# Graph network layer: the second norm moves from the node stage that stores its result to the edge stage that gathers it

## The chip, the cores and the metric

The kernel runs on one core of a Trainium2 chip. The time is the device time of one execution in microseconds (us); of the kernel before there are three runs, and the number compared is their median.

## What is computed

There are 50,000 nodes with 128 features each and 50,000 edges, sorted by destination. The reference, cut to the part that the change touches:

```
h   = relu(layernorm(x))                       # first norm, no gain
z   = (h - mean(h)) * rsqrt(var(h) + 1e-5)     # second norm; its gain and offset are folded into the weights
q   = z[dst] @ Wq ;  k = z[src] @ Wk + e ;  v = z[src] @ Wv + e
a   = softmax over the edges of a node of (q . k) / sqrt(32), 4 heads
out = sum over the edges of a node of a * v
```

After it come a gate, a residual and an MLP per node, and a second message passing whose edges gather from another table. Nothing of that is changed.

## The kernel before

The program is a row of stages with a barrier of all engines between them. Two of them matter here.

**First stage (lines 197 to 568): nodes, up to the second norm.** It runs over 49 groups of 1,024 nodes; in a group each of the 128 partitions holds G = 8 rows of 128 floats. The helper `pipeline` (L68) writes each engine's order of work: at step s an engine does one part of group s, then another part of group s-1 or s-2, and so on. SyncE loads x (L270) into a ring of four slots and stores the result (L284). VectorE (`nodes_a_vector`, L290) takes the moments of x (bn_stats L298, bn_aggr L303, L307) and of h, computes both offsets (L311), and does one row in eight of z (L325) and the copy of the norms to `stats` (L328), which later stages read. GpSimd raises the variances to the power -1/2 (L340). ScalarE (`nodes_a_scalar`, L357) computes h, eight activations of 128x128 a group (L365), and seven of the eight rows of z (L374). z goes to `z_table` in DRAM, one row of 512 bytes a node. Once the groups are through, VectorE, TensorE and the queues go on with weights and edge columns, and the stage ends with a barrier.

**Second stage (lines 574 to 904): edges of the attention.** It also has 49 groups, of 1,024 edges, and each group is worked in four quarters of 256 edges, u = 0 to 3. GpSimd gathers the rows of source and destination (L628), 16 indirect DMAs of 128 rows a group, into two slots `zs` and `zd`; it may run eight quarters ahead of the transposes (L623). TensorE transposes the gathered rows (`turn`, L674, the matmuls of L679), ScalarE copies them out of PSUM (`copy_z`, L757, L760), TensorE projects them to query, key and value (`project`, L682, L688 to L696), ScalarE copies the values (`copy_v`, L765), VectorE makes the scores (L820 to L824), the running maxima (L857 to L861) and the messages (L847), TensorE adds them up (`add_up`, L708, L712), and ScalarE copies the sums (`copy_sums`, L769). SyncE stores them.

Each engine works strictly down its own list, which `half(new, old)` writes out by hand; `new` is the group whose rows are turned and projected, `old` the one before it, whose messages are added up. For ScalarE (L771) the list is: copy of the turned edge attributes (L775), copy_z(new,0), the exponential of old (L781), copy_z(new,1), copy_v(new,0), two small copies of old (L788, L790), copy_z(new,2), copy_v(new,1), copy_sums(old,0), copy_z(new,3), copy_v(new,2), copy_sums(old,1), copy_v(new,3), copy_sums(old,2), copy_sums(old,3). For TensorE (L715):

```
turn_ea(new)  turn(new,0)  transpose alpha(old) L722
turn(new,1)   project(new,0)  count(old,0)  transposes back(old) L730, L731
turn(new,2)   project(new,1)  count(old,1)  add_up(old,0)
turn(new,3)   project(new,2)  count(old,2)  add_up(old,1)
              project(new,3)  count(old,3)  add_up(old,2)  add_up(old,3)
```

So quarter u+1 is turned ahead of the projection of quarter u. `turn` waits for the gathers of its quarter alone (L675) and for its PSUM bank.

Of the kernel before, what the change touches and what calls it, by code (L numbers as in the profile page):

```python
# [29 lines left out]
ALU = mybir.AluOpType  # L30
# [16 lines left out]
DV = D + H  # L47
ROW1 = D + 1
EPS = 1e-5
NEG = -3.0e38  # L50
# [53 lines left out]
def build(nc, x, src, dst, ea, ln1g, ln1b, wq, bq, wk, bk, wv, bv, we, wskip, bskip, wbeta,  # L104
# [23 lines left out]
    through_d = dram("through_d", [TE])  # L128
    z_table = dram("z_table", [N + 1, D])
    rows0 = dram("rows0", [EP + 1, ROW0])  # L130
# [6 lines left out]
    with ExitStack() as top:  # L137
# [59 lines left out]
        with phase() as (ctx, t, s):  # L197
# [52 lines left out]

            WAYS, ZA = 4, 7
            x_sb, h_sb, z_sb = t("xa", [P, WAYS, G, D]), t("ha", [P, 2, G, D]), t("za", [P, 2, G, D])

# [3 lines left out]
            norm = t("norma", [P, 4, 4, G])  # L257
            x_in, z_out = [s(f"xa_in{n}") for n in range(WAYS)], [s(f"za_out{n}") for n in range(2)]
            bn_done, aggr_done, var_ready, rstd_ready, norm_ready = (
                [s(f"a_{name}{n}") for n in range(2)] for name in ("bn_done", "aggr_done", "var_ready", "rstd_ready", "norm_ready"))  # L260
            h_ready, za_ready, zd_ready, stats_kept = s("a_h_ready"), s("a_za_ready"), s("a_zd_ready"), s("a_stats_kept")

            def nodes_a_sync(sp):
                def half(load, old):
                    if load:
                        g, slot, use = load
                        at_least(sp, h_ready, 2 * (g - WAYS + 1))
                        hold(sp, held)
                        rows = x[bass.ds(first_row(g), GR), :].rearrange("(p t) d -> p t d", t=G)
                        sp.dma_start(x_sb[:, slot], rows).then_inc(x_in[slot], 16)  # L270
                        if isinstance(g, int):
                            for to, of in loads[4 * g:4 * g + 4]:
                                sp.dma_start(to, of).then_inc(weights_in, 16)
                    if old:
                        g, slot, use = old
                        if isinstance(g, int) and g == NGN - 1:

                            sp.wait_ge(z_out[(g - 1) % 2], 16 * ((g - 1) // 2 + 1))
# [8 lines left out]
                for n in range(2):  # L287
                    sp.wait_ge(z_out[n], 16 * ((NGN - n + 1) // 2))

            def nodes_a_vector(dve):  # L290
# [23 lines left out]
                def half(new, mid, old):  # L314
                    if new:
                        g, slot, use = new
                        dve.wait_ge(x_in[slot], 16 * (use + 1))
                        moments(g, slot, 0, x_sb[:, slot], lambda k: None)
                    if old:
                        g, slot, use = old  # L320
                        offset(g, slot, 1)
                        dve.wait_ge(norm_ready[1], g + 1)
                        at_least(dve, z_out[slot % 2], 16 * (2 * use + slot // 2))
                        for k in range(ZA, G):
                            last = v.tensor_scalar(z_sb[:, slot % 2, k], h_sb[:, slot % 2, k], norm[:, slot, 2, k:k + 1],  # L325
                                                   norm[:, slot, 3, k:k + 1], ALU.mult, ALU.add)
                        last.then_inc(zd_ready, 1)
                        v.tensor_copy(stats[:, bass.ds(g, 1)].rearrange("p a b c -> p (a b) c"), norm[:, slot]).then_inc(stats_kept, 1)  # L328
                    if mid:
                        g, slot, use = mid  # L330
                        moments(g, slot, 1, h_sb[:, slot % 2], lambda k: dve.wait_ge(h_ready, 2 * g + k // 4 + 1) if k % 4 == 0 else None)
                    if new:
                        offset(new[0], new[1], 0)
                pipeline(dve, NGN, 3, half, WAYS)

            def nodes_a_gpsimd(pool):
                def power(g, slot, which):
                    pool.wait_ge(var_ready[which], g + 1)
                    at_least(pool, stats_kept, g - 3)
                    nc.gpsimd.tensor_tensor(norm[:, slot, 2 * which], var[:, which, slot % 2], half_neg[:, 0:G], ALU.pow).then_inc(rstd_ready[which], 1)  # L340
# [16 lines left out]
            def nodes_a_scalar(act):  # L357
                def half(mid, old):
                    if mid:
                        g, slot, use = mid  # L360
                        act.wait_ge(norm_ready[0], g + 1)
                        at_least(act, zd_ready, g - 1)
                        at_least(act, za_ready, g - 1)
                        for k in range(G):
                            last = nc.scalar.activation(h_sb[:, slot % 2, k], x_sb[:, slot, k], ACT.Relu, bias=norm[:, slot, 1, k:k + 1],  # L365
                                                        scale=norm[:, slot, 0, k:k + 1])
# [12 lines left out]
            block = nc.Block()  # L379
            with block:  # L380
# [16 lines left out]
                def _(act):  # L397
# [10 lines left out]
                    act.dma_start(src_pad[E:EP].rearrange("(a b) -> a b", a=16), pad_z[:, 0:n].bitcast(I32)).then_inc(padded, 16)  # L408
                    act.dma_start(z_table[N:N + 1, :], zrow[:, 0:D]).then_inc(padded, 16)
                    act.dma_start(rows0[EP:EP + 1, :], zrow[:]).then_inc(padded, 16)  # L410
# [163 lines left out]
        with phase() as (ctx, t, s):  # L574
            ps = lambda name: ctx.enter_context(nc.psum_tensor(name, [P, 512], F32))
            zs, zd = t("zs", [P, 2, G, D]), t("zd", [P, 2, G, D])
            at_s, at_d = t("at_s", [P, 2, G], I32), t("at_d", [P, 2, G], I32)
# [25 lines left out]
            same_ready, msg_ready, summed, sums_copied, prod_ready, counted = (s(n) for n in ("same_ready", "msg_ready", "summed", "sums_copied", "prod_ready", "counted"))  # L603
            at_ready, deg_done = s("at_ready"), s("deg_done")
            wea1 = t("wea1", [META, D + DV])
# [5 lines left out]
            with block:  # L611
                @block.gpsimd
                def _(pool):
# [7 lines left out]
                    def gather(g, slot, use, parts):  # L621
                        for u in parts:
# [42 lines left out]
                def _(pe):  # L665
# [8 lines left out]
                    def turn(g, slot, use, u):  # L674
                        pe.wait_ge(gathered[slot][u], 64 * (use + 1))  # L675
                        at_least(pe, z_copied, 4 * g + u - 1)
                        for j, z in enumerate((zs, zd)):
                            for k in range(2):
                                last = t_.transpose(p_tr[u % 2][:, (2 * j + k) * P:(2 * j + k + 1) * P], z[:, slot, 2 * u + k], ident[:])  # L679
                        last.then_inc(turned, 1)  # L680
# [1088 lines left out]
```

## Time and profile before

| | us |
|---|---|
| median of three runs (3493.49 to 3510.53) | 3496.38 |
| the profiled execution, its own time | 3496.37 |
| its span in the trace | 3494.7 |
| busy: TensorE matmul, VectorE, ScalarE, GpSimd | 2244.6, 2275.4, 1733.5, 2311.1 |

The profiled execution takes as long as the median run, so durations from its trace can be set against the median as they are. What lies outside the span is 1.7 us. The first stage with its tail takes up the first 330 us of the span, the second stage what follows, until about 1360 us. In the trace PE is TensorE, PEld its weight loads, DVE VectorE, ACT ScalarE, POOL GpSimd and SP SyncE. A row of the timeline has the start in us from the span's start, the length in us, the engine, the line, the operation with its tiles and the number of instructions merged into it, and in brackets how long the engine had been idle and who released it.

### The profile page before, as it was taken

The numbers are of one execution on the slowest core, as the hardware profiler recorded it, in microseconds if no ns is written. First come the engines' busy times: TensorE is split into PE (matmuls) and PEld (weight loads), VectorE is DVE, ScalarE is ACT, GpSimd is POOL, SyncE is SP. The second block draws the span as 40 slices with busy tenths as digits, with TensorE's granted clock in tenths as the row PEclk, the third lists the DMA queues.
The fourth block names the chain that finished last, engine by engine and source line by source line (L and its number), as shares of the span: only waits on it lengthen the run. The fifth ranks groups of instructions, "written<-read, shape, count | busy, mean of one in ns | idle before, by whom it ended". The sixth has DMA issues, their size and how long they took to land. (4 is left out here: it accounts for less than half of the span.)

```text
span 3494.7 us, 56764 instructions
## 1 busy us (share of the span) xinstructions
PE 2244.6 (64%) x13730; PEld 1809.0 (52%) x13730; DVE 2275.4 (65%) x9173; ACT 1733.5 (50%) x4075; POOL 2311.1 (66%) x2429
## 2 busy tenths in 40 slices
PE   0001777777788785599999999996433443455554
PEld 0001666666677774367666676664333332444444
DVE  8887666666666666588888888884111111687877
ACT  8995233333333332488888888884111112344443
POOL 5554777777777772565556556553777775777776
PEclk9998999999999996799999999997555555555555
DMA  6453233333333331333344444432667664566776
GB/s 207 173 175 103 83 92 97 97 92 92 97 96 92 92 99 52 82 112 114 110 113 110 107 110 111 113 100 78 131 128 131 130 131 101 131 147 147 155 139 132
DMA packets 253888, 401.93 MB, mean 115 GB/s; under 512 B 56515, under 2 KB 165456, under 8 KB 253728
## 3 DMA queue, kind: packets, MB, share of 16 engines
q1 hardware_dynamic: 183670, 265.77, 25.8%
q0 software_dynamic: 63424, 133.57, 19.7%
q10 hardware_dynamic: 6682, 1.46, 0.2%
q14 instruction: 86, 0.70, 0.1%
q8 instruction: 26, 0.43, 0.0%
HBM read 241.74 MB, written 160.29 MB: 115 GB/s over the span
## 5 line engine op out<-in xcount | busy, mean ns | idle before, releaser
L1159 POOL DMA_INDIRECT agg<-rows,at_n x392 | 396.6, 1012 | 149.6 <-issue 116.3
L1656 POOL DMA_INDIRECT aggc<-rows,at_nc x392 | 400.8, 1022 | 113.3 <-issue 104.9
L628 POOL DMA_INDIRECT zs<-z_table,at_s x392 | 382.6, 976 | 112.9 <-issue 102.0
L628 POOL DMA_INDIRECT zd<-z_table,at_d x392 | 374.5, 955 | 119.5 <-issue 104.6
L1481 POOL DMA_INDIRECT h2s<-h_table,at_s x392 | 373.9, 954 | 113.2 <-issue 89.4
L1534 PE MATMUL p_sum<-h2s,same 128*128 128x129 f32 x784 | 202.6, 434 | 314.5 <-DMA h2s<-h_table,at_s 226.2
L1222 PE MATMUL p_f<-z_t,w_t 128*128 128x512 f32 x784 | 377.9, 616 | 15.7 <-ACT act L1294 15.5
L1233 PE MATMUL p_f<-w_t,act 128*128 128x128 f32 x3136 | 383.8, 278 | 0.0
L1233 PEld LDWEIGHTS p_f<-w_t,act 128*128 128x128 f32 x3136 | 361.2, 192 | 22.2 <-issue 22.2
L1534 PEld LDWEIGHTS p_sum<-h2s,same 128*128 128x128 f32 x784 | 172.2, 320 | 344.7 <-issue 290.8
L1521 DVE TENSOR_SCALAR same<-dst_sb,dst_g 128x128 f32<-128x128 uint16 x392 | 83.3, 301 | 403.9 <-DMA dst_sb<-dst 370.0
L1294 ACT ACTIVATE act<-p_f,b_col 128x512 f32<-128x512 f32 x392 | 268.4, 687 | 55.8 <-PE p_f L1222 51.6
L1545 ACT ACTIVATE rows_sb<-p_sum 128x258 f32<-128x258 f32 x196 | 75.8, 387 | 432.6 <-PE p_sum L1534 432.6
L1679 ACT ACTIVATE h2c<-x1c,normc 128x128 f32<-128x128 f32 x392 | 155.9, 480 | 246.2 <-DVE dinv_g L1719 217.2
L765 ACT ACTIVATE v_sb<-p_v 128x264 f32<-128x264 f32 x196 | 76.7, 391 | 364.8 <-PE p_v L696 346.9
L340 POOL TENSOR_TENSOR norma<-vara,half_neg 128x8 f32<-128x8 f32 x98 | 160.5, 1638 | 136.4 <-DVE vara L307 136.4
L1222 PEld LDWEIGHTS p_f<-z_t,w_t 128*128 128x128 f32 x784 | 125.3, 190 | 233.1 <-ACT act L1294 195.7
L820 DVE TENSOR_TENSOR q_sb<-p_qk,bq_row 128x256 f32<-128x256 f32 x196 | 83.1, 424 | 226.2 <-PE p_qk L690 219.9
L1699 PE MATMUL p_mt<-ident,mixed 128*128 128x128 f32 x392 | 91.6, 410 | 215.3 <-DVE mixed L1725 215.3
L1705 PE MATMUL p_w<-wl_t,m_t 128*128 128x128 f32 x784 | 181.2, 425 | 57.7 <-DVE total L1734 57.7
L1705 PEld LDWEIGHTS p_w<-wl_t,m_t 128*128 128x128 f32 x784 | 169.4, 328 | 75.0 <-ACT m_t L1686 75.0
L679 PE MATMUL p_tr<-ident,zs 128*128 128x128 f32 x392 | 86.5, 303 | 188.7 <-DMA zd<-z_table,at_d 188.3
(317 smaller groups left out, 6405.0 us busy)
## 6 DMA issues: line engine op xcount, KB each, us to landing
rows<-rows_sb SPq DMA_DIRECT2D x49, 576.0 KB
h_table<-h2b SPq DMA_DIRECT2D x49, 516.0 KB, 2.9
rows<-rows_sb SPq DMA_DIRECT2D x49, 516.0 KB
xa<-in_x_dram SPq DMA_DIRECT2D x49, 512.0 KB, 3.7
z_table<-za SPq DMA_DIRECT2D x49, 512.0 KB, 2.9
dst_sb<-dst SPq DMA_DIRECT2D x98, 256.0 KB
xb<-in_x_dram SPq DMA_DIRECT2D x49, 512.0 KB, 4.1
x_table<-x1b SPq DMA_DIRECT2D x49, 512.0 KB, 3.2
```

The costliest lines, as they stand in the source:

```text
L340: nc.gpsimd.tensor_tensor(norm[:, slot, 2 * which], var[:, which, slot % 2], half_neg[:, 0:G], ALU.pow).then_inc(rstd_ready[which], 1)
L628: pool.indirect_dma_start(out=to[:, slot, k], out_offset=None, in_=z_table, in_offset=bass.IndirectOffsetOnAxis(ap=at[:, slot, k:k + 1], a ...
L1159: pool.indirect_dma_start(out=agg[:, ring, k], out_offset=None, in_=rows0, in_offset=bass.IndirectOffsetOnAxis(ap=at_n[:, ring, k:k + 1], ...
L1222: t_.matmul(p_f1[c % 2][:, :], w1_t[:, c * P:(c + 1) * P], z2_t[:, q].rearrange("p a b -> p (a b)"), start=True, stop=True).then_inc(S["f1 ...
L1233: last = t_.matmul(p_f2[q][:, k * D:(k + 1) * D], act1[:, q, c, k * P:(k + 1) * P], w2_t[:, c], start=False, stop=(k == 3 and c == 3))
L1294: a.activation(act1[:, q, c], p_f1[c % 2][:, :], ACT.Relu, bias=b1_col[:, c:c + 1]).then_inc(S["f1_copied"], 1)
L1481: pool.indirect_dma_start(out=h2s[:, slot, k], out_offset=None, in_=h2_table, in_offset=bass.IndirectOffsetOnAxis(ap=at_s[:, slot, k:k + 1 ...
L1534: last = nc.tensor.matmul(p_sum[u][:, j * ROW1:(j + 1) * ROW1], same[:, slot, 2 * u + j], h2s[:, slot, 2 * u + j], start=True, stop=True)
L1656: pool.indirect_dma_start(out=agg[:, slot, k], out_offset=None, in_=rows1, in_offset=bass.IndirectOffsetOnAxis(ap=at_n[:, slot, k:k + 1], ...
L1679: last = a.activation(h2[:, slot % 2, k], x1_sb[:, slot, k], ACT.Relu, bias=norm[:, slot, 1, k:k + 1], scale=norm[:, slot, 0, k:k + 1])
L1699: last = t_.transpose(p_mt[q][:, k * P:(k + 1) * P], mixed[:, 4 * q + k], ident[:])
L1705: last = t_.matmul(p_w[q][:, k * D:(k + 1) * D], m_t[:, q, k], wl_t[:], start=True, stop=True)
```

## The change

The first stage no longer computes z. It stores h, and behind the 128 floats of each row the two numbers of the second norm, scale and offset, in a table `hz_table` with rows of 130 floats (520 bytes). h gets four slots in place of two; the store is issued one step earlier in SyncE's list (depth 4 in place of 5) and waits for ScalarE's copies; ScalarE takes over the copy to `stats` and gets one that puts the two numbers behind h; VectorE loses L325 and L328. In the second stage the gathers fetch 520 bytes a row, and ScalarE applies the norm in place to the gathered rows, four activations of 128x128 a quarter, before TensorE may turn them. The diff, without the declarations of sizes and semaphores:

```diff
@@ nodes_a_sync
-                        sp.wait_ge(za_ready, g + 1)
+                        sp.wait_ge(stats_kept, 2 * g + 2)
                         hold(sp, held)
-                        sp.wait_ge(zd_ready, g + 1)
-                        hold(sp, held)
-                        rows = z_table[bass.ds(first_row(g), GR), :].rearrange("(p t) d -> p t d", t=G)
-                        sp.dma_start(rows, z_sb[:, slot % 2]).then_inc(z_out[slot % 2], 16)
+                        rows = hz_table[bass.ds(first_row(g), GR), :].rearrange("(p t) d -> p t d", t=G)
+                        sp.dma_start(rows, h_sb[:, slot]).then_inc(h_out[slot], 16)
-                pipeline(sp, NGN, 5, lambda load, a, b, c, old: half(load, old), WAYS)
+                pipeline(sp, NGN, 4, lambda load, a, b, old: half(load, old), WAYS)
@@ nodes_a_vector
                         offset(g, slot, 1)
-                        dve.wait_ge(norm_ready[1], g + 1)
-                        at_least(dve, z_out[slot % 2], 16 * (2 * use + slot // 2))
-                        for k in range(ZA, G):
-                            last = v.tensor_scalar(z_sb[:, slot % 2, k], h_sb[:, slot % 2, k], norm[:, slot, 2, k:k + 1],
-                                                   norm[:, slot, 3, k:k + 1], ALU.mult, ALU.add)
-                        last.then_inc(zd_ready, 1)
-                        v.tensor_copy(stats[:, bass.ds(g, 1)].rearrange("p a b c -> p (a b) c"), norm[:, slot]).then_inc(stats_kept, 1)
@@ nodes_a_scalar
-                        at_least(act, zd_ready, g - 1)
-                        at_least(act, za_ready, g - 1)
+                        at_least(act, h_out[slot], 16 * use)
                         for k in range(G):
-                            last = nc.scalar.activation(h_sb[:, slot % 2, k], x_sb[:, slot, k], ACT.Relu, ...
+                            last = nc.scalar.activation(h_sb[:, slot, k, 0:D], x_sb[:, slot, k], ACT.Relu, ...
...
                         act.wait_ge(norm_ready[1], g + 1)
-                        at_least(act, z_out[slot % 2], 16 * (2 * use + slot // 2))
-                        for k in range(ZA):
-                            last = nc.scalar.activation(z_sb[:, slot % 2, k], h_sb[:, slot % 2, k], ACT.Identity, bias=norm[:, slot, 3, k:k + 1],
-                                                        scale=norm[:, slot, 2, k:k + 1])
-                        last.then_inc(za_ready, 1)
+                        nc.scalar.activation(h_sb[:, slot, :, D:HZ].rearrange("p t c -> p c t"), norm[:, slot, 2:4], ACT.Copy).then_inc(stats_kept, 1)
+                        nc.scalar.activation(stats[:, bass.ds(g, 1)].rearrange("p a b c -> p (a b) c"), norm[:, slot], ACT.Copy).then_inc(stats_kept, 1)
@@ second stage, gathers
-                                    pool.indirect_dma_start(out=to[:, slot, k], out_offset=None, in_=z_table,
+                                    pool.indirect_dma_start(out=to[:, slot, k], out_offset=None, in_=hz_table,
@@ second stage, turn on TensorE
-                        pe.wait_ge(gathered[slot][u], 64 * (use + 1))
+                        pe.wait_ge(normed, 4 * g + u + 1)
...
-                                last = t_.transpose(p_tr[u % 2][...], z[:, slot, 2 * u + k], ident[:])
+                                last = t_.transpose(p_tr[u % 2][...], z[:, slot, 2 * u + k, 0:D], ident[:])
@@ second stage, ScalarE
+                    def normalise(g, slot, use, u):
+                        act.wait_ge(gathered[slot][u], 64 * (use + 1))
+                        for k in (2 * u, 2 * u + 1):
+                            for z in (zs, zd):
+                                last = a.activation(z[:, slot, k, 0:D], z[:, slot, k, 0:D], ACT.Identity, bias=z[:, slot, k, D + 1:HZ], scale=z[:, slot, k, D:D + 1])
+                        last.then_inc(normed, 1)
...
                             g, slot, use = new
+                            normalise(*new, 0)
                             act.wait_ge(ea_turned, g + 1)
                             a.activation(ea_tr[:, slot], p_ea, ACT.Copy).then_inc(ea_ready, 1)
                             copy_z(*new, 0)
...
                         if new:
+                            normalise(*new, 1)
                             copy_z(*new, 1)
                             copy_v(*new, 0)
...
                             if new and u < 2:
+                                normalise(*new, u + 2)
                                 copy_z(*new, u + 2)
```

## Rows read from the trace of the kernel before

**Rows 1.** The profile page: its head, and the granted TensorE clock in 40 slices.

```profile
span 3494.7 us, 56764 instructions
...
PEclk9998999999999996799999999997555555555555
```

**Rows 2.** Two stretches: busy PE, PEld, DVE, ACT, POOL, then granted clock, DMA share, GB/s.

```profile
0.00:305.00 305.00, 0.00 (x0) 0.00 (x0) 262.44 (x1863) 286.59 (x729) 167.70 (x118) 1.00 0.52 178
400.00:500.00 100.00, 74.80 (x600) 67.09 (x599) 63.64 (x236) 30.91 (x78) 76.95 (x89) 1.00 0.35 96
```

**Rows 3.** Timeline of VectorE in the first stage, one step (start, length, instruction).

```profile
151.56 1.64 DVE L298 BATCH_NORM_STATS2 six<-ha 128x6 f32<-128x128 f32 x8
...
156.73 0.16 DVE L311 SCALAR_TENSOR_TENSOR norma<-mva,norma 128x8 f32<-128x8 f32 x1
...
157.28 1.63 DVE L298 BATCH_NORM_STATS2 six<-ha 128x6 f32<-128x128 f32 x8
```

**Rows 4.** Timeline of ScalarE over the same step.

```profile
151.78 2.79 ACT L374 ACTIVATE za<-ha,norma 128x128 f32<-128x128 f32 x7
...
157.75 2.79 ACT L374 ACTIVATE za<-ha,norma 128x128 f32<-128x128 f32 x7
```

**Rows 5.** Timeline of VectorE: an early offset of the first norm.

```profile
15.78 0.16 DVE L311 SCALAR_TENSOR_TENSOR norma<-mva,norma 128x8 f32<-128x8 f32 x1
```

**Rows 6.** Timeline of VectorE: the last offset of the second norm.

```profile
305.17 0.17 DVE L311 SCALAR_TENSOR_TENSOR norma<-mva,norma 128x8 f32<-128x8 f32 x1 [1.75 <-POOL norma L340]
```

**Rows 7.** The page's DMA issues: loads of x in the first stage.

```profile
xa<-in_x_dram SPq DMA_DIRECT2D x49, 512.0 KB, 3.7
```

**Rows 8.** The page's groups: gathers and transposes of the second stage.

```profile
L628 POOL DMA_INDIRECT zs<-z_table,at_s x392 | 382.6, 976 | 112.9 <-issue 102.0
...
L679 PE MATMUL p_tr<-ident,zs 128*128 128x128 f32 x392 | 86.5, 303 | 188.7 <-DMA zd<-z_table,at_d 188.3
```

**Rows 9.** Timeline of one group of the second stage, all engines.

```profile
701.98 0.44 PE L679 MATMUL p_tr<-ident,zs 128*128 128x128 f32 x2 [1.58 <-DMA zd<-z_table,at_d]
...
704.99 0.39 ACT L765 ACTIVATE v_sb<-p_v 128x264 f32<-128x264 f32 x1 [1.72 <-PE p_v L696]
...
705.71 0.40 ACT L769 ACTIVATE rows_sb<-p_sum 128x272 f32<-128x272 f32 x1 [0.33 <-PE p_sum L712]
...
708.75 0.40 ACT L769 ACTIVATE rows_sb<-p_sum 128x272 f32<-128x272 f32 x1 [0.33 <-PE p_sum L712]
...
709.29 0.70 PE L712 MATMUL p_sum<-msgs,same 128*128 128x136 f32 x4 [0.58 <-ACT rows_sb L769]
...
710.03 0.40 ACT L769 ACTIVATE rows_sb<-p_sum 128x272 f32<-128x272 f32 x1 [0.88 <-PE p_sum L712]
...
710.22 0.43 PE L679 MATMUL p_tr<-ident,zs 128*128 128x128 f32 x2
...
710.71 0.27 PE L722 MATMUL p_small<-ident,alpha 128*32 128x128 f32 x1
...
711.88 0.44 PE L679 MATMUL p_tr<-ident,zs 128*128 128x128 f32 x2 [0.90 <-DMA zd<-z_table,at_d]
...
712.41 0.31 ACT L781 ACTIVATE weight<-below 32x128 f32<-32x128 f32 x1 [0.82 <-DVE below L861]
...
715.56 0.22 ACT L790 ACTIVATE rows_sb<-p_small 128x64 f32<-128x64 f32 x1
```

**Rows 10.** One source line, the transposes of the gathered rows: first and last start.

```profile
L679 PE MATMUL p_tr<-ident,zs x392: 272/273/475, 345.4 to 1338.8; 128*128 128x128 f32 x196
```

**Rows 11.** Timeline of TensorE: transposes that came after a wait.

```profile
363.59 0.69 PE L679 MATMUL p_tr<-ident,zs 128*128 128x128 f32 x2 [2.96 <-DMA zd<-z_table,at_d]
```

**Rows 12.** Timeline of ScalarE: the copy of the values after them.

```profile
368.89 0.39 ACT L765 ACTIVATE v_sb<-p_v 128x264 f32<-128x264 f32 x1 [3.55 <-PE p_v L696]
```

**Rows 13.** Timeline of TensorE elsewhere in the stage: transposes after a wait.

```profile
451.76 0.44 PE L679 MATMUL p_tr<-ident,zs 128*128 128x128 f32 x2 [2.68 <-DMA zd<-z_table,at_d]
```

**Rows 14.** Timeline of TensorE later in the stage: transposes after a wait.

```profile
1041.11 0.69 PE L679 MATMUL p_tr<-ident,zs 128*128 128x128 f32 x2 [1.20 <-DMA zd<-z_table,at_d]
```

More of the change, by code:

```diff
@@ L48 @@
 ROW1 = D + 1
+HZ = D + 2
 EPS = 1e-5
@@ L128, in build @@
     through_d = dram("through_d", [TE])
-    z_table = dram("z_table", [N + 1, D])
+    hz_table = dram("hz_table", [N + 1, HZ])
     rows0 = dram("rows0", [EP + 1, ROW0])
@@ L248, in build @@
             assert len(loads) <= 4 * 8
-            WAYS, ZA = 4, 7
-            x_sb, h_sb, z_sb = t("xa", [P, WAYS, G, D]), t("ha", [P, 2, G, D]), t("za", [P, 2, G, D])
+            WAYS = 4
+            x_sb, h_sb = t("xa", [P, WAYS, G, D]), t("ha", [P, WAYS, G, HZ])
             six = t("six", [P, 2, 2, G, 6])
@@ L257, in build @@
             norm = t("norma", [P, 4, 4, G])
-            x_in, z_out = [s(f"xa_in{n}") for n in range(WAYS)], [s(f"za_out{n}") for n in range(2)]
+            x_in, h_out = ([s(f"{name}{n}") for n in range(WAYS)] for name in ("xa_in", "ha_out"))
             bn_done, aggr_done, var_ready, rstd_ready, norm_ready = (
                 [s(f"a_{name}{n}") for n in range(2)] for name in ("bn_done", "aggr_done", "var_ready", "rstd_ready", "norm_ready"))
-            h_ready, za_ready, zd_ready, stats_kept = s("a_h_ready"), s("a_za_ready"), s("a_zd_ready"), s("a_stats_kept")
+            h_ready, stats_kept = s("a_h_ready"), s("a_stats_kept")
             def nodes_a_sync(sp):
@@ L276, in half @@
                         if isinstance(g, int) and g == NGN - 1:
-                            sp.wait_ge(z_out[(g - 1) % 2], 16 * ((g - 1) // 2 + 1))
-                        sp.wait_ge(za_ready, g + 1)
+                            sp.wait_ge(h_out[(g - 1) % WAYS], 16 * ((g - 1) // WAYS + 1))
+                        sp.wait_ge(stats_kept, 2 * g + 2)
                         hold(sp, held)
-                        sp.wait_ge(zd_ready, g + 1)
-                        hold(sp, held)
-                        rows = z_table[bass.ds(first_row(g), GR), :].rearrange("(p t) d -> p t d", t=G)
-                        sp.dma_start(rows, z_sb[:, slot % 2]).then_inc(z_out[slot % 2], 16)
-                pipeline(sp, NGN, 5, lambda load, a, b, c, old: half(load, old), WAYS)
-                for n in range(2):
-                    sp.wait_ge(z_out[n], 16 * ((NGN - n + 1) // 2))
+                        rows = hz_table[bass.ds(first_row(g), GR), :].rearrange("(p t) d -> p t d", t=G)
+                        sp.dma_start(rows, h_sb[:, slot]).then_inc(h_out[slot], 16)
+                pipeline(sp, NGN, 4, lambda load, a, b, old: half(load, old), WAYS)
+                for n in range(WAYS):
+                    sp.wait_ge(h_out[n], 16 * ((NGN - n + WAYS - 1) // WAYS))
             def nodes_a_vector(dve):
@@ L338, in power @@
                     pool.wait_ge(var_ready[which], g + 1)
-                    at_least(pool, stats_kept, g - 3)
+                    at_least(pool, stats_kept, 2 * (g - 3))
                     nc.gpsimd.tensor_tensor(norm[:, slot, 2 * which], var[:, which, slot % 2], half_neg[:, 0:G], ALU.pow).then_inc(rstd_ready[which], 1)
@@ L361, in half @@
                         act.wait_ge(norm_ready[0], g + 1)
-                        at_least(act, zd_ready, g - 1)
-                        at_least(act, za_ready, g - 1)
+                        at_least(act, h_out[slot], 16 * use)
                         for k in range(G):
-                            last = nc.scalar.activation(h_sb[:, slot % 2, k], x_sb[:, slot, k], ACT.Relu, bias=norm[:, slot, 1, k:k + 1],
+                            last = nc.scalar.activation(h_sb[:, slot, k, 0:D], x_sb[:, slot, k], ACT.Relu, bias=norm[:, slot, 1, k:k + 1],
                                                         scale=norm[:, slot, 0, k:k + 1])
@@ L408, in _ @@
                     act.dma_start(src_pad[E:EP].rearrange("(a b) -> a b", a=16), pad_z[:, 0:n].bitcast(I32)).then_inc(padded, 16)
-                    act.dma_start(z_table[N:N + 1, :], zrow[:, 0:D]).then_inc(padded, 16)
+                    act.dma_start(hz_table[N:N + 1, :], zrow[:, 0:HZ]).then_inc(padded, 16)
                     act.dma_start(rows0[EP:EP + 1, :], zrow[:]).then_inc(padded, 16)
@@ L575, in build @@
             ps = lambda name: ctx.enter_context(nc.psum_tensor(name, [P, 512], F32))
-            zs, zd = t("zs", [P, 2, G, D]), t("zd", [P, 2, G, D])
+            zs, zd = t("zs", [P, 2, G, HZ]), t("zd", [P, 2, G, HZ])
             at_s, at_d = t("at_s", [P, 2, G], I32), t("at_d", [P, 2, G], I32)
@@ L603, in build @@
             same_ready, msg_ready, summed, sums_copied, prod_ready, counted = (s(n) for n in ("same_ready", "msg_ready", "summed", "sums_copied", "prod_ready", "counted"))
-            at_ready, deg_done = s("at_ready"), s("deg_done")
+            at_ready, deg_done, normed = s("at_ready"), s("deg_done"), s("normed")
             wea1 = t("wea1", [META, D + DV])
@@ L678, in turn @@
                             for k in range(2):
-                                last = t_.transpose(p_tr[u % 2][:, (2 * j + k) * P:(2 * j + k + 1) * P], z[:, slot, 2 * u + k], ident[:])
+                                last = t_.transpose(p_tr[u % 2][:, (2 * j + k) * P:(2 * j + k + 1) * P], z[:, slot, 2 * u + k, 0:D], ident[:])
                         last.then_inc(turned, 1)
```

2 lines of the change are left out of this document (1 added, 1 removed).

## The prediction

> **What bounds the kernel now.** The profiled execution stands for the median: its own time, 3496.37 us, is the median's to 0.01 us, and 1.7 us of it lie outside the span [rows 1]. I read it by stages, first the busy time of each engine in a stretch, then the timeline of one step, to see which engine never pauses.
>
> In the first stage ScalarE is busy 286.59 of 305 us and VectorE 262.44 [rows 2]. The timeline tells how close they are. ScalarE's bursts of seven z rows start 5.97 us apart [rows 4], and between them lie only the eight activations of h: it never rests, and sets the pace. VectorE's step is 157.28 - 151.56 = 5.72 us [rows 3].
>
> In the second stage ScalarE looks free (30.91 of 100 us busy), TensorE is busy 74.80 us and GpSimd 76.95 [rows 2]. GpSimd sets the pace: a gather costs (382.6 + 112.9) / 392 = 1.264 us with the gap that its issue leaves, 16 of them 20.2 us a group. TensorE has slack against this, but little: it waits for gathered rows 188.7 us in all, 188.7 / 49 = 3.85 us a group [rows 8]. That number decides the case. ScalarE's 69 idle us of 100 do not: it idles because it waits for TensorE, and TensorE for it.
>
> **The change in the first stage.** ScalarE loses seven activations and gets two small copies, about 0.2 us each (an estimate after its smallest copy, 0.22 us [rows 9]); with the 5.97 - 2.79 = 3.18 us of h it needs about 3.6 us a step. VectorE is then the last: without the z row, the wait ahead of it and the copy, the next bn_stats would start 0.08 us after the offset of 156.73 in place of 157.28, 0.47 us earlier. Its step falls to 5.25 us. From the first row's 15.78 [rows 5] to 305.17 [rows 6] there are now 289.4 us for 47 steps and an end. Then there will be 47 x 5.25 = 247 us, the same end of 5.4 us, and some 5.6 us of loop turns and one late power that VectorE has today behind ScalarE's back: 258 us. The stage gains **32 us**. GpSimd has two powers a step in either case, and is busy 167.70 of 305 us [rows 2].
>
> SyncE's list is the cover to check. The load of x for step s now sits behind the store of group s-4 and its wait for ScalarE's copies, one group later than before. ScalarE makes them about 4 us into VectorE's step; the load is needed about 6 us later and lands in 3.7 us [rows 7]. If that cover were gone, by landings above 6 us, the step would stretch to the 5.97 of before and the 32 us would go; above that a gain of nothing is the bound. The store grows from 512 to 520 bytes a row, 1.6% of a traffic that takes 0.52 of the DMA engines [rows 2]: costed at nothing, the same slack hides it.
>
> **The change in the second stage.** A gather of 520 bytes in place of 512: below nothing no reason is seen, above it 1.6% of the landing; I take nothing, since GpSimd's time is its own issuing. The price is four activations a quarter, 16 a group. Seven take 2.79 us [rows 4]; four take 2.79 x 4/7 = 1.59 to 1.63 with the first one's start. With the hand-over to TensorE (a sum copy ends at 708.75 + 0.40 = 709.15, the add_up behind it starts at 709.29, 0.14 later [rows 9]) I take 1.73 us for each quarter, called N. As a load this fits: ScalarE's 0.309 x 20.2 = 6.2 us a group and 6.9 more are 13.1 of 20.2. But where N stands in ScalarE's list, TensorE cannot work around it: the turn of quarter u+1 waits for N(u+1), the projection of u is queued behind that turn, the copy of its values waits for the projection, and N(u+2) is queued behind that copy. What used to overlap becomes one chain through both engines. Take the gathers as always there, and T(u) as the start of the turn; the lengths are from one group at full clock [rows 9]:
>
> - T(0) to T(1): the exponential of the old group ends 712.41 + 0.31 - 710.22 = 2.50 after T(0), and N(1) is behind it: 4.23 us. Today TensorE turns quarter 1 right behind the alpha transpose.
> - T(1) to T(2): the last of the two small copies ends at 715.78, 3.90 after T(1); with N: 5.63.
> - T(2) to T(3): by the same pattern one quarter on, the sum copy ends at 706.11, 4.13 after the turn of 701.98; with N: 5.86.
> - T(3) to the next T(0): the last sum copy ends at 710.43, 8.45 after T(3); with N: 10.18. Today T(0) starts at 710.22, ahead of that copy's end.
>
> The sum is **25.9 us a group** against 20.2. GpSimd then waits for TensorE through the ring, and its pace no longer matters. Turns run from 345.4 to 1338.8 today [rows 10], 993.4 us. Then: 13 us for the first group's three quarters without an old one, and 48 x 25.9 = 1243, in all 1256: +263 us. The stage's end behind the last turn stays.
>
> **TensorE's clock.** The chain leaves TensorE idle some 3.4 us between T(0) and T(1), about 2.2 before each other turn. After a wait of 2.96 us the turn took 0.69 us, the clock was at its lower level of 1.2 GHz [rows 11], and the value copy came 368.89 - 363.59 = 5.30 us after it [rows 12], where it comes 704.99 - 701.98 = 3.01 us after at full clock [rows 9]: 2.29 us a quarter. After 2.68 us the turn took 0.44, at 2.4 GHz [rows 13]; after only 1.20 us behind the short turn of quarter 0 it took 0.69 again [rows 14]. So a fall ahead of T(1), where the wait is longest and little work lies before it, I take in each group, 2.29 us, and ahead of T(2) and T(3) in a third of the groups each, 1.5 us. Bounds: no fall, 0; all quarters at the lower level, 4 x 2.29 + 0.7 for the small work = 9.9 us. I take 3.8, nearer to the rows with a fall after a like wait: 29.7 us a group. 48 x 29.7 + 13 - 993.4 = **+445 us**.
>
> The sum: 3496.4 - 32 + 445 = 3909, said as 3910 us. The Trainium skill (TensorE: Matmul & The Clock Gate, section "HAM oscillation — how this bites in real kernels") tells of a kernel whose waits between bursts of matmuls put the array back to half rate, so that every burst started cold. By that rule each quarter here would start low, which is the rival of the low clock below; the wait of 2.68 us without a fall [rows 13] speaks against its holding for every quarter.
>
> **The rivals.**
> - *The other side: GpSimd still sets the pace.* The place is the 3.85 us a group that TensorE waits for rows. If ScalarE's work for a quarter fell into those waits and added less than 3.85 us a group, nothing of it would show and the first stage's gain would stand: 3496.4 - 32 = 3464 us. Against it: N comes behind the rows' arrival, not before it, and even 4 x 1.73 = 6.9 us is past the point. Chance 0.04; another 0.01 that a late x in the first stage and that cover together leave the time within 0.5%.
> - *Only N itself is added*, because the rest still overlaps: 20.2 - 3.85 + 6.9 = 23.3 us a group, 48 x 23.3 + 13 - 993.4 = +138, 3602 us. Against it: the lists, as written above. 0.06.
> - *The chain without a fall of the clock*: +263, 3727 us. For it: 400 to 500 us shows 1.00 granted, with waits of 2.68 us in it [rows 2, 13]. 0.15.
> - *The clock low throughout*: 25.9 + 9.9 = 35.8, 48 x 35.8 + 13 - 993.4 = +738, 4202 us. For it: later stages stay at five tenths for 1000 us [rows 1]. Against it: a quarter at low clock fills TensorE and the clock came back within one quarter above. 0.08.
> - That the change doesn't do what it says would need loads of activation tables between exponential and Identity, on ScalarE's list: it would lengthen the chain, the same sign, and is in the range.
>
> **How the numbers follow.** The forecast has 0.66. Its own range is 3775 to 4040, from 1 to 6.5 us a group for the clock in place of 3.8. The range 3700 to 4070 takes in the chain without falls and leaves out GpSimd's pace, N alone and the low clock, 0.19. About 0.5%, 17 us, is what a measurement of this kernel can tell from no change: faster 0.04, same 0.01, slower 0.95.
>
> **What would show it.** In the changed profile: VectorE's step in the first stage at 5.25 us with ScalarE idle some 1.6 us in each; in the second stage T(0) to T(0) near 26 us plus the clock's part, in steps of about 4.2, 5.6, 5.9 and 10.2; TensorE waiting for ScalarE's normalisation and no longer for gathers; GpSimd waiting for turns; a granted clock of 0.75 to 0.9. It is wrong if GpSimd still never waits there, if T(1) follows T(0) within 2 us, or if the clock stays at 1.00.

## The result, and the profile after

The changed kernel takes 3973.7 us against 3493.7 us (medians of ten runs each), a ratio of 1.1395 with a 95% interval of 1.136 to 1.1431: **480 us slower**. The profiled execution's span is 3972.4 us.

The page of the changed kernel, its head, the granted clock in 40 slices and two of the costliest groups:

```profile
span 3972.4 us, 57091 instructions
...
PEclk9996777777777777776899999999955555555565
...
L616 POOL DMA_INDIRECT zs<-hz_table,at_s x392 | 375.8, 959 | 547.2 <-PE p_tr L667 466.9
...
L667 PE MATMUL p_tr<-ident,zs 128*128 128x128 f32 x392 | 106.7, 363 | 448.6 <-ACT zd L749 448.6
```

The gathers of the second stage, which were kept back only by their own issue before [rows 8], now wait 466.9 us for the transposes of L667. The transposes no longer wait for gathers but 448.6 us for the activations of L749, the new norm. The clock, at nine tenths and more in that stage before [rows 1], reads seven. The first stage and 100 us of the second; the columns are the stretch, its length, busy PE, PEld, DVE, ACT, POOL, then granted clock, DMA share and GB/s:

```profile
0.00:280.00 280.00, 0.00 (x0) 0.00 (x0) 241.42 (x1769) 168.38 (x489) 167.67 (x118) 1.00 0.57 197
700.00:800.00 100.00, 68.85 (x425) 63.33 (x426) 44.49 (x164) 40.48 (x104) 51.27 (x59) 0.80 0.25 62
```

GpSimd fell from 76.95 to 51.27 busy of 100 us, VectorE from 63.64 to 44.49 [rows 2]; ScalarE rose from 30.91 to only 40.48 and is still the idlest. No engine is full: the mark of a chain.

Where the time went follows from the first and last start of one source line in each stage. The transposes (L679 before, L667 now), and the first gathers of the two stages behind:

```profile
L667 PE MATMUL p_tr<-ident,zs x392: 272/329/477, 319.7 to 1807.6; 128*128 128x128 f32 x196
```

```profile
L1157 POOL DMA_INDIRECT agg<-rows,at_n x392: 940/945/1999, 1878.9 to 2815.6; - x196
```

```profile
L1479 POOL DMA_INDIRECT h2s<-h_table,at_s x392: 940/944/1067, 2896.7 to 3390.6; - x196
```

The first turn comes at 319.7 in place of 345.4: the first stage gained **25.7 us**. The turns spread over 1807.6 - 319.7 = 1487.9 us in place of 993.4 [rows 10]: the second stage lost **494.5 us**. The rest of the span, 3972.4 - 1807.6 = 2164.8 us against 3494.7 - 1338.8 = 2155.9, is 8.9 us longer, though nothing in it was changed.

The first stage, VectorE and ScalarE in the timeline:

```profile
152.05 1.64 DVE L297 BATCH_NORM_STATS2 six<-ha 128x6 f32<-128x128 f32 x8
...
157.30 1.64 DVE L297 BATCH_NORM_STATS2 six<-ha 128x6 f32<-128x128 f32 x8
```

```profile
154.79 3.19 ACT L356 ACTIVATE ha<-xa,norma 128x128 f32<-128x128 f32 x8 [1.83 <-DVE norma L310]
```

VectorE's step is 157.30 - 152.05 = 5.25 us, and ScalarE, which never rested before [rows 4], waits 1.83 us for it. Here the two engines have changed places as the bound. Where the loop turns, the step is longer, as the starts of ScalarE's bursts of h tell:

```profile
160.03 3.18 ACT L356 ACTIVATE ha<-xa,norma 128x128 f32<-128x128 f32 x8 [1.83 <-DVE norma L310]
...
165.90 3.18 ACT L356 ACTIVATE ha<-xa,norma 128x128 f32<-128x128 f32 x8 [2.45 <-DVE norma L310]
...
171.09 3.19 ACT L356 ACTIVATE ha<-xa,norma 128x128 f32<-128x128 f32 x8 [1.78 <-DVE norma L310]
```

165.90 - 160.03 = 5.87 us, then 5.19; each fourth step is such a one. And one load of x comes late once the stage is under way, which none did before; VectorE's wait for it:

```profile
41.63 1.65 DVE L297 BATCH_NORM_STATS2 six<-xa 128x6 f32<-128x128 f32 x8 [2.54 <-DMA xa<-in_x_dram]
```

The second stage, one group in the timeline, from quarter 0's turn to the next quarter 0's:

```profile
711.69 0.64 PE L667 MATMUL p_tr<-ident,zs 128*128 128x128 f32 x2 [1.99 <-ACT zd L749]
...
714.47 0.31 ACT L777 ACTIVATE weight<-below 32x128 f32<-32x128 f32 x1 [1.00 <-DVE below L859]
714.68 0.48 ACT L749 ACTIVATE zs<-zs 128x128 f32<-128x128 f32 x1
...
716.37 0.69 PE L667 MATMUL p_tr<-ident,zs 128*128 128x128 f32 x2 [3.40 <-ACT zd L749]
...
721.92 0.39 ACT L760 ACTIVATE v_sb<-p_v 128x264 f32<-128x264 f32 x1 [3.80 <-PE p_v L684]
...
722.79 0.48 ACT L749 ACTIVATE zs<-zs 128x128 f32<-128x128 f32 x1
...
724.48 0.44 PE L667 MATMUL p_tr<-ident,zs 128*128 128x128 f32 x2 [1.94 <-ACT zd L749]
```

```profile
729.14 0.39 ACT L760 ACTIVATE v_sb<-p_v 128x264 f32<-128x264 f32 x1 [3.37 <-DVE msgs L845]
...
731.84 0.44 PE L667 MATMUL p_tr<-ident,zs 128*128 128x128 f32 x2 [2.02 <-ACT zd L749]
...
741.52 0.40 ACT L764 ACTIVATE rows_sb<-p_sum 128x272 f32<-128x272 f32 x1 [0.88 <-PE p_sum L700]
...
743.62 0.43 PE L667 MATMUL p_tr<-ident,zs 128*128 128x128 f32 x2 [1.83 <-ACT zd L749]
```

This is the chain. Quarter 1's turn waits 3.40 us for ScalarE's four activations, which began only at 714.68, behind the exponential of 714.47. Its transposes take 0.69 us, so the clock is at 1.2 GHz, and the next value copy (of quarter 0, which is projected behind this turn) comes 721.92 - 716.37 = 5.55 us later. Only behind it and the small copies do the activations for quarter 2 start, at 722.79, and its turn at 724.48. Quarter 2's turn itself is quick (0.44), but the value copy behind it comes 4.66 us later in place of 3.01 [rows 9]: the clock fell after the turn had begun. (The row of 729.14 names VectorE's messages as the releaser, whose last one ended 0.05 us before it; but what the copy wants of them is a message of the group before the old one, long done. By the kernel it waited for TensorE's projections.) The same stretch by two us, columns as above:

```profile
722.00:724.00 2.00, 0.54 (x4) 0.20 (x2) 1.19 (x6) 1.73 (x7) 1.46 (x4) 1.00 0.15 33
724.00:726.00 2.00, 1.52 (x11) 1.52 (x12) 0.52 (x3) 1.02 (x3) 0.03 (x1) 0.86 0.15 33
726.00:728.00 2.00, 2.00 (x12) 2.00 (x11) 0.62 (x2) 0.00 (x0) 1.70 (x2) 0.50 0.15 33
728.00:730.00 2.00, 1.82 (x11) 1.48 (x10) 1.97 (x9) 0.54 (x2) 1.39 (x3) 0.79 0.12 33
730.00:732.00 2.00, 0.16 (x1) 0.17 (x2) 0.34 (x2) 1.78 (x5) 0.75 (x1) 1.00 0.29 67
```

From 722 to 724 TensorE waits and the clock still reads 1.00; it falls while TensorE is at work again, and is back by the next wait. Ahead of quarter 1, where the wait is longest, it often falls earlier: in 33 of the 49 groups inside the wait, as here between 407 and 409 us, where TensorE does nothing:

```profile
407.00:408.00 1.00, 0.00 (x0) 0.00 (x0) 0.93 (x4) 0.29 (x2) 0.70 (x2) 0.99 1.01 280
408.00:409.00 1.00, 0.00 (x0) 0.00 (x0) 1.00 (x6) 1.00 (x4) 0.69 (x2) 0.50 1.12 203
```

Means over all 49 groups, worked out from the start of each quarter's transposes in the timeline, beside the steps of the prediction at full clock:

| step, us | predicted, full clock | measured | more |
|---|---|---|---|
| T(0) to T(1) | 4.23 | 4.25 | 0.0 |
| T(1) to T(2) | 5.63 | 7.82 | 2.2 |
| T(2) to T(3) | 5.86 | 7.34 | 1.5 |
| T(3) to the next T(0) | 10.18 | 11.18 | 1.0 |
| group | 25.9 | 30.6 | 4.7 |

### The profile page after: what moved, and what is told of

It reads as the page before. It is cut to its first block and busy times, and to the rows that moved or that the text cites. A ratio compares the mean times of both kernels' runs of the same rounds, so it can differ in the third digit from the quotient of the medians.

```text
span 3972.4 us, 57091 instructions
## 1 busy us (share of the span) xinstructions
PE 2483.8 (63%) x13730; PEld 2036.8 (51%) x13730; DVE 2253.5 (57%) x9075; ACT 1912.0 (48%) x4614; POOL 2311.3 (58%) x2429
## 5 line engine op out<-in xcount | busy, mean ns | idle before, releaser
L616 POOL DMA_INDIRECT zs<-hz_table,at_s x392 | 375.8, 959 | 547.2 <-PE p_tr L667 466.9
L616 POOL DMA_INDIRECT zd<-hz_table,at_d x392 | 377.5, 963 | 130.5 <-issue 121.4
L667 PE MATMUL p_tr<-ident,zs 128*128 128x128 f32 x392 | 106.7, 363 | 448.6 <-ACT zd L749 448.6
L667 PEld LDWEIGHTS p_tr<-ident,zs 128*128 128x128 f32 x392 | 46.5, 166 | 491.4 <-ACT zd L749 398.1
```

## The experiments

**1. The norm left out.** Does anything but the activations cost time?

```diff
@@ turn on TensorE; normalise() and its four calls are gone
-                        pe.wait_ge(normed, 4 * g + u + 1)
+                        pe.wait_ge(gathered[slot][u], 64 * (use + 1))
```

> The kernel after, but the second stage leaves out the norm of the gathered rows: the turns wait for the gathers again. Everything else of the change stays (h and its two numbers in rows of 520 bytes, the lighter first stage). My theory, that all of the loss is the chain that the four activations a quarter make through ScalarE and TensorE, expects GpSimd's pace of 20.2 to 20.5 us a group again and the first stage's gain of 26 us left over: 3468 us, between 3460 and 3480. If gathers of 520 bytes or the new store cost something by themselves, it lies above 3494 us.

Measured: 3472.2 us against 3489.1, ratio 0.9952 (0.994 to 0.9965). The transposes, and the first gathers of the next two stages:

```profile
L667 PE MATMUL p_tr<-ident,zs x392: 272/273/476, 320.4 to 1311.1; 128*128 128x128 f32 x196
```

```profile
L1147 POOL DMA_INDIRECT agg<-rows,at_n x392: 940/945/2000, 1379.3 to 2315.3; - x196
```

```profile
L1469 POOL DMA_INDIRECT h2s<-h_table,at_s x392: 940/944/1063, 2396.5 to 2890.3; - x196
```

The turns spread over 990.7 us, as before. So rows of 520 bytes and the new store cost nothing that shows, and the first stage's 25 us are real. Not all of them arrive: the medians, taken side by side, differ by 17. (The span is 26.1 us shorter than that of [rows 1], but that profile is of an execution of 3496 us, and the kernel before takes 3489 here.) All of the loss lies in the activations and what hangs on them.

**2. The norm moved to where TensorE is busy.** Same instructions, other places in ScalarE's list.

```diff
-                    def half(new, old):
+                    def half(ahead, new, old):
-                            normalise(*new, 0)
...
-                            normalise(*new, 1)
                             copy_z(*new, 1)
+                            normalise(*new, 2)
                             copy_v(*new, 0)
...
                             if new and u < 2:
-                                normalise(*new, u + 2)
                                 copy_z(*new, u + 2)
+                            if new and u == 0:
+                                normalise(*new, 3)
+                            if ahead and u > 0:
+                                normalise(*ahead, u - 1)
...
-                    pipeline(act, NGE, 2, half)
+                    pipeline(act, NGE, 3, half)
```

> The kernel after with the same activations, each quarter's four moved up in ScalarE's list to a place where TensorE is busy projecting: quarter 2's behind the copy of the turned quarter 1, quarter 3's behind that of quarter 2, and quarters 0 and 1 of the next group into the last part of this one. If the place in the list is the cause, GpSimd sets the pace again and the time is 3470 us, 3460 to 3490, below the kernel before. If the rival holds, that 16 more activations a group cost their own time wherever they stand (3602 us by the prediction, or more with a contended memory), it stays above 3590 us.

Measured: 3478.9 us, ratio 0.9983 (0.996 to 1.0007). Its transposes, and 100 us of the second stage:

```profile
L667 PE MATMUL p_tr<-ident,zs x392: 272/329/474, 321.0 to 1316.4; 128*128 128x128 f32 x196
```

```profile
400.00:500.00 100.00, 81.80 (x605) 75.10 (x606) 62.96 (x238) 60.50 (x160) 76.81 (x87) 0.91 0.37 97
```

ScalarE is busy 60.50 of 100 us, twice what it was [rows 2], GpSimd is back at 76.81, and the turns spread over 995.4 us. Sixteen more activations a group cost 2 us over the whole stage where they stand beside TensorE's work (5 against experiment 1), and 494.5 us where they stand between two pieces of it. The rival that they cost their own time anywhere falls. The clock falls here too, behind the one long wait of a group, and the turns of quarter 1 start slow in 48 of 49 groups; as GpSimd sets the pace, that costs nothing that shows:

```profile
710.08 0.70 PE L700 MATMUL p_sum<-msgs,same 128*128 128x136 f32 x4 [3.41 <-ACT rows_sb L764]
```

**3. The activations alone, in the kernel before.**

```diff
+                    def normalise(g, slot, use, u):
+                        act.wait_ge(gathered[slot][u], 64 * (use + 1))
+                        for k in (2 * u, 2 * u + 1):
+                            for z in (zs, zd):
+                                last = a.activation(z[:, slot, k], z[:, slot, k], ACT.Identity)
+                        last.then_inc(normed, 1)
@@ called at the four places of the change; turn() waits for normed
```

> The kernel before with nothing of the change except four in-place activations of 128x128 a quarter (Identity, so that the values stay) at the places of the new norm, and the turns waiting for them. The chain theory expects the whole loss of the second stage without the first stage's gain: turns spread over 1488 us in place of 993, so 3494 + 495 = 3989 us, 3960 to 4020. If the wider rows or the operands read from the gathered rows had a part in it, it lies clearly below that.

Measured: 3655.6 us, ratio 1.0471 (1.0442 to 1.05): a third of the loss that I expected. Two of the four in the timeline of ScalarE there:

```profile
711.70 0.30 ACT L761 ACTIVATE zs<-zs 128x128 f32<-128x128 f32 x1
711.90 0.30 ACT L761 ACTIVATE zd<-zd 128x128 f32<-128x128 f32 x1
```

All of one line of them:

```profile
L761 ACT ACTIVATE zs<-zs x392: 292/298/312, 345.0 to 1505.4; 128x128 f32<-128x128 f32 x196
```

And the second of four in the changed kernel, whose first is the one of 722.79 shown above:

```profile
723.17 0.48 ACT L749 ACTIVATE zd<-zd 128x128 f32<-128x128 f32 x1
```

Without operands an activation of 128x128 takes 0.30 us and the next starts 0.20 us later; with scale and offset read from a column it is 0.48 and 0.38. My copy had lost what makes the norm slow. So I changed only that:

```diff
-                                last = a.activation(z[:, slot, k], z[:, slot, k], ACT.Identity)
+                                last = a.activation(z[:, slot, k], z[:, slot, k], ACT.Identity, bias=metag[:, 0, 0, META:META + 1], scale=ones[:, 0:1])
```

> The kernel before with four in-place activations a quarter as in the experiment before it, but with scale and offset read from a column of ones and one of zeros, one number a partition, as the new norm reads them. There, without such operands, one took 0.30 us and the next began 0.20 us later, and the time was 3656 us in place of the 3989 expected. If the operands are what makes the form slow (0.48 us, next 0.385 us later, as in the kernel after), this run loses what the change loses: 3489 + 495 = 3984 us, 3950 to 4010. If the rest of the change (rows of 520 bytes, the table written by the first stage) had a part, it stays near 3656 us.

Measured: 3992.9 us against 3496.9, ratio 1.1421 (1.1394 to 1.1447). Its activations and its transposes:

```profile
L761 ACT ACTIVATE zs<-zs,metag,ones x392: 477/481/493, 344.3 to 1833.8; 128x128 f32<-128x128 f32 x196
```

```profile
L679 PE MATMUL p_tr<-ident,zs x392: 272/329/477, 346.0 to 1834.9; 128*128 128x128 f32 x196
```

The turns spread over 1488.9 us, the changed kernel's 1487.9. This kernel has nothing of the change but the wait for four activations with operands a quarter, and it has the whole loss. The Trainium skill (ScalarE: Activation LUTs, section "What ACT_TABLE_LOAD costs") gives an activation with immediate scale and offset 186 ns + 0.833 ns an element of a row, and some 93 ns more for each operand that is read per partition. For 128 elements that makes an estimate of 293 and 479 ns. The traces agree: the medians of the rows above are 298 and 481 ns.

**4. Half the activations.** Only the destination rows get the norm; that of the source rows is left out.

```diff
-                            for z in (zs, zd):
+                            for z in (zd,):
```

> The kernel after with the norm applied to the destination rows alone, two activations a quarter in place of four; the norm of the source rows is left out. Each quarter's wait is 0.77 us shorter, the chain at full clock 25.2 - 3.1 = 22.1 us a group. The run with 0.20 us steps, whose wait was about as short (0.9 us), lost the clock only ahead of quarter 1, 1 us a group: so 23 us a group, 48 x 23 + 13 = 1117 us of turns in place of 1488, and 3974 - 371 = 3603 us, 3570 to 3650. If the clock fell as often as with four, 4.7 us a group more than the chain, it would be 26.8 us a group and 3785 us. If only the number of activations counted, half of the loss of 480 us would go: 3734 us.

Measured: 3642.0 us, ratio 1.0432 (1.0398 to 1.0466). Its transposes:

```profile
L667 PE MATMUL p_tr<-ident,zs x392: 272/328/477, 320.4 to 1480.0; 128*128 128x128 f32 x196
```

The four steps are 3.31, 6.28, 4.93 and 9.34 us, the same to 0.1 as those of experiment 3 without operands (3.33, 6.21, 4.96, 9.35), whose four quick activations make a wait of the same length. 23.9 us a group, where I had said 23. What counts is the length of ScalarE's piece in the chain, not the number of its instructions. Halving it took off 332 of the 480 us, more than half, for two reasons: a part of the wait was already covered by TensorE's slack against GpSimd, and the clock now falls ahead of quarter 1 alone (48 of 49 turns take the full 0.69 us there, none elsewhere).

**5. TensorE kept busy in its waits.** How much of the loss is clock?

```diff
-                        pe.wait_ge(normed, 4 * g + u + 1)
                         at_least(pe, z_copied, 4 * g + u - 1)
+                        for _ in range(28 if u == 1 else 16):
+                            t_.transpose(p_tr[u % 2][:, 0:P], ident[:], ident[:])
+                        pe.wait_ge(normed, 4 * g + u + 1)
```

> The kernel after with TensorE kept busy in its waits: 28 transposes of the identity before the turn of quarter 1 and 16 before each other one, into the PSUM bank that the real transposes overwrite. If the fall of the clock is 4.7 us of the 30.6 us a group, as the steps between turns say against the 25.9 us of the chain at full clock, the time falls by 48 x 4.7 = 226 us to 3748 us, between 3720 and 3800, with a granted clock near 1.00 in the second stage. If the chain itself is longer than I worked out and the clock matters little, it stays within 50 us of 3974.

Measured: 3711.2 us, ratio 1.0622 (1.0598 to 1.0647). 100 us of its second stage:

```profile
400.00:500.00 100.00, 94.76 (x796) 87.91 (x794) 52.59 (x196) 49.14 (x127) 70.80 (x81) 1.00 0.32 84
```

The clock is at 1.00 and the time falls by 263 us, although TensorE now does more work: 37 us more than I had expected, and below the range that I had given. From one copy of a turned quarter to the next the steps are 4.00, 5.44, 5.70 and 10.08 us, 25.2 us a group: the chain at full clock, which the prediction had worked out as 25.9. Against these 25.2 the clock costs 30.6 - 25.2 = 5.4 us a group, not the 4.7 of the table, whose column starts from the predicted steps. What stays, 3711 - 3489 = 222 us, is that chain less the first stage's gain.

**6. One move.** Quarter 1's activations ahead of the exponential.

```diff
                             copy_z(*new, 0)
+                            normalise(*new, 1)
...
-                            normalise(*new, 1)
                             copy_z(*new, 1)
```

> The kernel after with one move: quarter 1's four activations stand ahead of the exponential of the old group in ScalarE's list, in place of behind it. The step from quarter 0's turn to quarter 1's falls from 4.25 to about 3.0 us, 48 x 1.25 = 60 us less: 3914 us, 3880 to 3930. If the shorter wait of TensorE there also keeps its clock at full level for quarter 1 (2.2 us a group more), it is about 3810 us. If the place in the list did not matter, it would stay at 3974.

Measured: 3816.4 us, ratio 1.0937 (1.0903 to 1.0971). Its transposes and 100 us of the second stage:

```profile
L667 PE MATMUL p_tr<-ident,zs x392: 272/327/477, 321.2 to 1645.3; 128*128 128x128 f32 x196
```

```profile
400.00:500.00 100.00, 67.05 (x445) 60.96 (x446) 47.67 (x178) 46.69 (x121) 67.11 (x76) 0.86 0.32 81
```

The steps are 2.96, 6.86, 5.73 and 11.70 us, 27.3 a group. The first fell by 1.3 us, as worked out. The time is the one that I gave for a quarter 1 at full clock, but not for that reason: all 49 of its turns still take 0.69 us, though the step behind it is shorter, 6.86 for 7.82. What got its full clock back is quarter 2 (5.73 for 7.34; the chain's is 5.86), and the last step is longer than before, 11.70 for 11.18. A line moved at one place changed where in the group the clock falls. That a wait of one place moves the falls of the others I can show, but not foretell.

**7. The moved norm once more, for a narrower interval.**

> The kernel with the norm moved to where TensorE is busy, unchanged from its first run, for a narrower interval: there it had 3479 us against 3489 and an interval that reached 1. Its trace has the first turn 24 us earlier and the end of the span 21 us earlier than before's. If that gain is real, the ratio is 0.994 to 0.998 with an interval below 1; if it was one profile's luck, the interval holds 1 again.

Measured: 3484.9 us against 3496.9, ratio 0.9989 (0.9964 to 1.0014). The medians differ by 12 us, but the interval holds 1 again. The version that takes the change's gain without its loss is as fast as the kernel before as far as this can be measured; a gain isn't shown.

**8. A larger table in the kernel before.** Where do the 25 us go?

```diff
-    z_table = dram("z_table", [N + 1, D])
+    z_table = dram("z_table", [(N + 1) * (D + 2)])[0:(N + 1) * D].rearrange("(n d) -> n d", d=D)
```

> The kernel before with one difference: the table of z is declared 1.6% larger in DRAM, as the changed one is, and used as before, so that every table behind it lies where it lies in the changed kernel. In the five profiles with the changed first stage the untouched node stage behind the attention (first gather of the aggregate to first gather of the next edge stage) took 1016.7 to 1017.8 us, in the three with the old one 1010.8 to 1013.1. If the place of the tables does it, this stage takes 1016 to 1018 us here and the whole about 5 us more than before. If it is something else, it takes 1010 to 1013 and the ratio's interval holds 1.

Measured: 3492.7 us against 3498.2, ratio 0.9983 (0.9967 to 0.9999). The first gathers of the aggregate and of the next edge stage:

```profile
L1159 POOL DMA_INDIRECT agg<-rows,at_n x392: 940/945/1997, 1408.2 to 2339.0; - x196
```

```profile
L1481 POOL DMA_INDIRECT h2s<-h_table,at_s x392: 940/944/1073, 2421.3 to 2915.3; - x196
```

2421.3 - 1408.2 = 1013.1 us: the place of the tables is not it. With the changed first stage this untouched stage takes 1016.7 to 1017.8 us in every profile (2896.7 - 1878.9 = 1017.8 in the changed kernel), with the old one 1010.8 to 1013.1. So some 5 of the 25 us are given back there. All that lies behind the last turn, up to the end of the span, takes 2157.4 to 2164.8 us in the seven profiles with the changed first stage and 2152.1 to 2155.9 in the four with the old one: 8 us more on average, the size of what experiment 1 left missing between 25 and 17. Why stays open. The run also shows how far an interval is to be trusted here: a declared size that no instruction uses came out at 0.9983.

## Why the prediction was right, and where it was not

- **The bound of the second stage, right.** The 3.85 us a group of TensorE's waits decided, not the 69 idle us of ScalarE. Experiments 1 and 2 show it from both sides: without the activations, or with them beside TensorE's work, GpSimd's pace returns.
- **The chain, right within 3%.** Predicted 25.9 us a group at full clock, measured 25.2 (experiment 5); its first step was 4.25 for 4.23 even with the falls. The rival that only N itself is added (23.3 us a group) falls with it.
- **The clock, mis-sized.** This is the term that failed. I took 3.8 us a group, of them 1.5 for a fall ahead of T(2) and T(3) in a third of the groups each. Measured are 2.2 for T(1), as taken, but 1.5 for T(2) and 1.0 for T(3), 4.7 in all. At full clock the value copy comes 3.0 us behind the turn; it came later behind T(1) and T(2) in all 49 groups, and behind T(3) in 34. Nor is it mostly a fall ahead of the turn, but for T(1): the turns of quarter 2 start quick in 48 of 49 groups, those of quarter 3 in 31, and the clock falls behind them. Looking at turns after a wait alone [rows 11, 13] hid that. By experiment 5 the clock is worth 263 us, where I had 182. That the second stage came out only 50 us longer than forecast is in part luck: the chain, 0.7 us a group too long, made up for some 32 of those 81 us.
- **The rival of the low clock throughout, and the rule behind it.** Not every quarter starts at half rate, and the granted clock is 0.80, not 0.5. But the rule of the Trainium skill named in the prediction (TensorE: Matmul & The Clock Gate, section "HAM oscillation — how this bites in real kernels") came nearer than my reading of the wait of 2.68 us without a fall [rows 13]: here waits of 1.94 and 2.02 us lay between bursts, and the bursts behind them ran in part at the lower level in 49 and 34 of 49 groups.
- **The first stage, right in kind, 6 us too large.** 25.7 us in place of 32. The step of 5.25 us came; but each fourth step, where the loop turns, takes some 5.87 us, and VectorE waits for x for 7.0 us in all, where it was 4.9. I had put 5.6 us down for all of that, and it measures 10.7: 272.79 - 15.34 = 257.45 us for the 47 steps from the second to the last start of the first norm's offset (L310), less 47 x 5.25. And the end, from there to the last offset at 279.82, takes 7.0 us. I had taken it as 5.4, a figure that no row shows: in the kernel before it took 305.17 - 297.34 = 7.8. SyncE's list was cover enough but for the one wait of 2.54 us at 41.63.
- **The stages behind, taken as unchanged,** are 8.9 us longer. That is the open point of experiment 8.

In all: -26 + 495 + 9 = 478 us of span, where I had -32 + 445 = 413. The range held the result; the forecast was 64 us short, 50 of them in the second stage.

## What to carry to other kernels

An engine that is idle two thirds of the time has no room if its idle time is a wait for the engine that waits for it: write out both lists, and add a new instruction's length at the place where it stands. Where work must move to such an engine, put it behind what releases the other one, not in front (experiment 2: turns over 995.4 us in place of 1487.9). And where TensorE is part of the chain, a gap in its work can cost more than its length: here the clock took as much again as the waits did, while in experiment 2, where GpSimd set the pace, its falls cost nothing that shows.

## What the runs showed of the hardware that I had not expected

- Scale and offset read per partition make an activation of 128x128 take 0.48 us in place of 0.30, and the next start 0.38 in place of 0.20 us later. With the chain and the clock behind it, that was some 330 us in the two kernels of experiment 3: the turns spread over 1488.9 us with the operands and over 1506.1 - 346.5 = 1159.6 without.
- TensorE's clock fell behind waits of 1.9 to 2.0 us, not in the wait but once TensorE was at work again, behind quarter 2's turn in all 49 groups and behind quarter 3's in 34. Ahead of quarter 1 it lay inside the wait, of 3.1 to 3.4 us, in 33 groups. In the kernel before, single waits of 2.68 us left it alone [rows 13]. 76 transposes a group that do nothing, put into the waits, made the kernel 263 us faster.
